# Expert stages: the tile product left in its PSUM bank, and the router's small tiles in PSUM

## The chip, the cores and the metric

One Trainium2 chip (trn2), one program on its 8 cores. Each core works on one of 8 inputs of 256 tokens by 256 features, with the same weights, and no core waits for another. The metric is the device time of the slowest core in microseconds (us). The kernel before takes 764.36 us, the median of 3 runs (762.69 to 764.71).

## The reference, cut to what matters

Eight blocks follow one another: attention, experts, retention, experts, attention, experts, a state-space scan, experts. The change touches only the four expert blocks. They are of two kinds, both in float32:

```python
# 16 experts, best 4 of them, width 176; a shared expert of width 704 behind a sigmoid gate (blocks 2 and 4)
probs = softmax(h @ router_w.T); top_vals, top_idx = top_k(probs, 4)
comb = top_vals / max(sum(top_vals), 1e-9), placed at top_idx
y = einsum('eni,eih->enh', silu(g) * u, w_down)          # g, u: h @ w_gate[e], h @ w_up[e]
out = einsum('enh,ne->nh', y, comb) + sigmoid(h @ sh_gate_w) * shared(h)
# 8 experts, best 2 of them, width 176; a shared expert of width 352, no gate (blocks 6 and 8)
mask = softmax(x @ gate_w.T) at its two best places
out = einsum('ned,ne->nd', (silu(x @ w1) * (x @ w3)) @ w2, mask) + shared(x)
```

## The kernel before, in words

`ffn_block` runs one expert block. All experts compute every token. The hidden columns, the shared expert's first, are cut into T tiles of 128: T = 28 with SHARED = 6 tiles of the shared expert, or T = 14 with SHARED = 3. The block works with features or hidden columns on the 128 partitions and the 256 tokens in the free dimension. float32 products are made of three matmuls of rounded parts (`pe_three`, L171 to L173): high by high, high by low, low by high. So whatever enters TensorE is first split into a high part (rounded copy, ScalarE) and a low part (value minus high).

For each tile t these steps follow, each on its engine in the order that the loops write down; semaphores tie the engines together:

- SP loads the tile's weights (384 KB) into a ring of 6 (L621), ScalarE makes `w_h` (`high`, L705), GpSimd (POOL) makes `w_l` (L178, 768 elements a partition) and so frees the ring slot.
- TensorE, `gate_up(t)`: 12 matmuls into the PSUM bank gu[t % 4], gate in its first half, up in its second. It waits for `w_l` and for the bank to be free (`wait_freed`): for a shared tile until the product was taken (`hidden_done`), for a routed one until `act_done`.
- ScalarE, `silu(t)` (L711): act_g in SBUF from the gate half.
- VectorE (DVE), `activate(t)`: act_g times the up half. For a shared tile the result is `hidden` in SBUF (L783), for a routed tile act_g (L786), and `weigh(t)` (L793) multiplies it with the tokens' shares, which TensorE has spread over the partitions by a one-hot matmul (`broadcast(t)`, L647) into one of two PSUM banks bcast, giving `hidden` in SBUF.
- ScalarE, `high_hidden(t)` (L717), then VectorE, `low_hidden(t)` (L798): the two parts of hidden.
- TensorE, `project(t)`: 6 matmuls that add into the two out banks; it waits for `hidden_low`.

The order on the engines is what the change touches. TensorE starts with gate_up of tiles 0 to 3; then, in step t, it does gate_up(t+4), broadcast(t+3) for routed steps, project(t). The first two broadcasts come in step SHARED-1, two more in step SHARED. ScalarE's step t is high_hidden(t+1), high(t+6), silu(t+4). VectorE's step t is weigh(t+2), low_hidden(t+1), activate(t+4). In the last four steps nothing is left of gate_up, silu and activate.

Ahead of these steps VectorE computes the router (L802 to L829): softmax, the best 8 of each token (`max`), `match_replace` to take them out (`rest`), the shares as a difference, and the shares in three bfloat16 parts (`split_share`, L826 to L829). These small instructions (8 to 34 elements) are strung between the first activates: best_of, activate(0), take_share, activate(1), low_hidden(0), activate(2), split_share, activate(3), then step 0 with low_hidden(1). All their tiles are in SBUF, except the logits. TensorE turns the parts (L695) in step SHARED-2, VectorE copies them to `shares` (L867). In the blocks of 16 experts VectorE also adds the gated shared part in step SHARED-1 (L861), for which project(SHARED) waits.

```python
def wait_freed(eng, t):                                   # L608
    if t < SHARED: eng.wait_ge(hidden_done, t + 1)
    else:          eng.wait_ge(act_done, t - SHARED + 1)
```

Of the kernel before, what the change touches and what calls it, by code (L numbers as in the profile page):

```python
# [15 lines left out]
F32 = mybir.dt.float32  # L16
# [544 lines left out]
def ffn_block(nc, sh, loads, following, tag, weights, experts, top, n_tiles, shared, gated):  # L561
# [24 lines left out]
    with ExitStack() as ctx:  # L586
# [6 lines left out]
        hidden = sb("hidden", [P, HIDDEN, S])  # L593
        hidden_h, hidden_l = sb("hidden_h", [P, HIDDEN, S], F32R), sb("hidden_l", [P, HIDDEN, S], F32R)
        logit, exps = sb("logit", [P, CT, R]), sb("exps", [P, CT, R])
        top1, total, inv, gate = sb("top1", [P, CT]), sb("total", [P, CT]), sb("inv", [P, CT]), sb("gate", [P, CT])
        probs, rest = sb("probs", [P, CT, E + pad]), sb("rest", [P, CT, E + pad])
        best = sb("best", [P, CT, 8])
        share, left = sb("share", [P, CT, E]), sb("left", [P, CT, E])
# [6 lines left out]
        logits = bcast[1][:, 0:CT * R].rearrange("p (j r) -> p j r", j=CT)  # L606
        turned = bcast[0][:, 0:S // 2].bitcast(BF16)
        block = ctx.enter_context(nc.Block())  # L608

        def wait_freed(eng, t):  # L610

            if t < SHARED:
                eng.wait_ge(hidden_done, t + 1)
            else:
                eng.wait_ge(act_done, t - SHARED + 1)
# [14 lines left out]
        def _(pe):  # L630
# [12 lines left out]
            def broadcast(t):  # L643
                k = t - SHARED
                if k >= 2:
                    pe.wait_ge(hidden_done, t - 1)
                nc.tensor.matmul(bcast[k % 2][:, 0:S], onehot[:, k * P:(k + 1) * P], shares[:, :],  # L647
                                 start=True, stop=True).then_inc(bcast_done, 1)
# [30 lines left out]
            for t in range(T):  # L679
# [7 lines left out]
                if t == SHARED:  # L687
                    broadcast(SHARED + 2)
                if t >= SHARED and t + 3 < T:
                    broadcast(t + 3)  # L690
# [9 lines left out]
        def _(act):  # L700
# [12 lines left out]
            def high_hidden(t):  # L713
                act.wait_ge(hidden_done, t + 1)
                if t >= HIDDEN:
                    act.wait_ge(down_done, t - HIDDEN + 1)
                nc.scalar.activation(hidden_h[:, t % HIDDEN, :], hidden[:, t % HIDDEN, :], ACT.Copy).then_inc(hidden_high, 1)  # L717
# [49 lines left out]
        def _(dve):  # L767
# [6 lines left out]
            def wait_hidden_slot(t):  # L774
                if t >= HIDDEN:
                    dve.wait_ge(hidden_high, t - HIDDEN + 1)
                    dve.wait_ge(hidden_low, t - HIDDEN + 1)

            def activate(t):
                dve.wait_ge(silu_done, t + 1)  # L780
                if t < SHARED:
                    wait_hidden_slot(t)
                    nc.vector.tensor_tensor(hidden[:, t % HIDDEN, :], act_g[:, t % BANKS, :], gu[t % BANKS][:, 1, :],  # L783
                                            ALU.mult).then_inc(hidden_done, 1)
                else:
                    nc.vector.tensor_tensor(act_g[:, t % BANKS, :], act_g[:, t % BANKS, :], gu[t % BANKS][:, 1, :],  # L786
                                            ALU.mult).then_inc(act_done, 1)

            def weigh(t):
                dve.wait_ge(bcast_done, t - SHARED + 1)  # L790
                dve.wait_ge(act_done, t - SHARED + 1)
                wait_hidden_slot(t)
                nc.vector.tensor_tensor(hidden[:, t % HIDDEN, :], act_g[:, t % BANKS, :], bcast[(t - SHARED) % 2][:, 0:S],  # L793
                                        ALU.mult).then_inc(hidden_done, 1)

            def low_hidden(t):
                dve.wait_ge(hidden_high, t + 1)
                nc.vector.tensor_tensor(hidden_l[:, t % HIDDEN, :], hidden[:, t % HIDDEN, :], hidden_h[:, t % HIDDEN, :].bitcast(F32),  # L798
# [54 lines left out]
            for t in range(T):  # L853
                if t >= SHARED - 1 and t + 2 < T:
                    weigh(t + 2)
                if t + 1 < T:
                    low_hidden(t + 1)
# [1520 lines left out]
```

## Time and profile before

| | |
|---|---|
| median of 3 runs | 764.36 us (762.69 to 764.71) |
| the profiled execution | 765.38 us |
| its span on the slowest core (core 2), which the views show | 763.0 us |
| spans of the other cores | core 3: 762.2 us, the rest 755.6 to 759.2 us |
| busy shares: TensorE matmul, VectorE, ScalarE, GpSimd | 90%, 70%, 61%, 56% |
| GpSimd in the state-space block, stretch 560 to 640 us | busy 72.0 of 80 us |
| first expert block, 16 experts | from 104 to 174 us on core 2 |
| second, 16 experts | 240 to 309 us |
| third, 8 experts | 466 to 509 us |
| fourth, 8 experts | 718 to 761 us |

The views come from one execution recorded by the hardware profiler. PE is TensorE, DVE VectorE, ACT ScalarE, POOL GpSimd. In a timeline a row is: start in us, duration in us, engine, line, operation, out<-in, sizes, count, and in brackets the idle time before it and who ended it; rows of like instructions that follow without a pause are merged. Matmuls overlap: one is listed with 0.28 us, but the next starts 0.12 us after it when the granted clock is full. PEclk is the granted TensorE clock, 1.00 being 2.4 GHz and 0.50 being 1.2 GHz. Most numbers below are of core 2, the slowest.

### The profile page before, as it was taken

The page shows a single profiled execution, that of the slowest core. Times are in us where ns is not written, and L with a number is a line of the kernel's source. Part 1 is how long each engine was busy: PE and PEld are TensorE (multiplying, and loading weights), DVE is VectorE, ACT ScalarE, POOL GpSimd, SP SyncE. Part 2 cuts the span into 40 slices and gives each one's busy share as a digit, 9 for nine tenths or more (in the row PEclk, how much of TensorE's full clock was granted, in tenths as well). Part 3 has the DMA queues.
Part 4 walks back from the last instruction along what each step waited for, and adds up shares of the span by engine and source line. Part 5 has one row for each costly group of instructions (what it writes and reads, how often), then busy time and mean ns, then how long its engine had stood idle before and what let it go on. Part 6 is the DMA issues. An engine that isn't in the chain of part 4 may idle for free. (4 is left out here: it accounts for less than half of the span.)

```text
span 763.0 us, 12982 instructions; the slowest of 8 cores (755.6 to 763.0 us)
## 1 busy us (share of the span) xinstructions
PE 688.2 (90%) x4458; PEld 593.5 (78%) x4458; DVE 537.8 (70%) x1016; ACT 467.5 (61%) x1131; POOL 428.2 (56%) x306
## 2 busy tenths in 40 slices
PE   3999999998988999779999998888599999999888
PEld 2888868995756999578988976876478878788688
DVE  2777767554524754578888775755899999999476
ACT  3655346652115665446656546447899999998344
POOL 2444256644114675546756526630578989898564
PEclk9899999999999999989999999899699999999989
DMA  6544025675002668002322602805336455653040
GB/s 189 169 147 125 2 78 172 187 232 163 1 1 57 173 188 274 12 0 71 104 71 70 178 3 77 219 13 148 115 88 103 102 104 100 101 100 67 24 142 15
DMA packets 31009, 79.82 MB, mean 105 GB/s; under 512 B 4465, under 2 KB 5873, under 8 KB 30594
## 3 DMA queue, kind: packets, MB, share of 16 engines
q1 hardware_dynamic: 30946, 79.01, 39.3%
q8 instruction: 36, 0.59, 0.3%
q14 instruction: 27, 0.22, 0.1%
HBM read 78.60 MB, written 0.39 MB: 104 GB/s over the span
## 5 line engine op out<-in xcount | busy, mean ns | idle before, releaser
L2079 POOL TENSOR_TENSOR ss_hc<-ss_state,ss_crow 128x1024 f32<-128x1024 f32 x64 | 148.9, 2354 | 46.7 <-DVE ss_state L2170 46.7
L178 POOL TENSOR_TENSOR f_w_l<-ffn_inputs,f_w_h 128x768 fp32r<-128x768 f32 x84 | 140.1, 1686 | 52.1 <-ACT f_w_h L705 52.0
L2170 DVE TENSOR_TENSOR_SCAN ss_state<-ss_decay,ss_dbu 128x1024 f32<-128x1024 f32 x64 | 141.8, 2268 | 0.3 <-issue 0.2
L1947 PE MATMUL ss_y<-ss_hc,ident 128*128 128x256 f32 x512 | 119.8, 385 | 6.8 <-DVE ss_rest L2109 5.8
L1947 PEld LDWEIGHTS ss_y<-ss_hc,ident 128*128 128x128 f32 x512 | 95.4, 193 | 19.3 <-issue 6.2
L2035 ACT ACTIVATE ss_decay<-ss_dt,ss_a_neg 128x256 f32<-128x256 f32 x256 | 106.7, 506 | 0.0
L171 PE MATMUL f_gu<-f_x_h,f_w_h 128*128 128x256 f32 x336 | 99.1, 295 | 3.0 <-POOL f_w_l L178 2.1
L172 PE MATMUL f_gu<-f_x_l,f_w_h 128*128 128x256 f32 x336 | 96.7, 288 | 0.0
L173 PE MATMUL f_gu<-f_x_h,f_w_l 128*128 128x256 f32 x336 | 96.5, 287 | 0.0
L705 ACT ACTIVATE f_w_h<-ffn_inputs 128x768 fp32r<-128x768 f32 x84 | 70.0, 845 | 9.1 <-PE f_out L173 8.4
L178 POOL TENSOR_TENSOR a_w_l<-attn_inputs,a_w_h 128x512 fp32r<-128x512 f32 (+1 forms) x32 | 63.0, 1971 | 22.3 <-ACT a_w_h L1526 17.7
L171 PEld LDWEIGHTS f_gu<-f_x_h,f_w_h 128*128 128x128 f32 x336 | 66.1, 197 | 5.4 <-POOL f_w_l L178 3.0
L2051 ACT ACTIVATE ss_scaled_u<-ss_uT,ss_bT 128x256 f32<-128x256 f32 x160 | 68.1, 506 | 0.0
L172 PEld LDWEIGHTS f_gu<-f_x_l,f_w_h 128*128 128x128 f32 x336 | 66.3, 197 | 0.0
L173 PEld LDWEIGHTS f_gu<-f_x_h,f_w_l 128*128 128x128 f32 x336 | 66.1, 197 | 0.0
L786 DVE TENSOR_TENSOR f_act_g<-f_act_g,f_gu 128x256 f32<-128x256 f32 x66 | 27.6, 419 | 51.7 <-ACT f_act_g L711 51.7
L171 PE MATMUL f_out<-f_w_h,f_hidden_h 128*128 128x256 f32 x168 | 54.3, 323 | 6.8 <-DVE f_hidden_l L798 6.8
L711 ACT ACTIVATE f_act_g<-f_gu 128x256 f32<-128x256 f32 x84 | 32.0, 381 | 42.7 <-PE f_gu L173 42.4
L798 DVE TENSOR_TENSOR f_hidden_l<-f_hidden,f_hidden_h 128x256 fp32r<-128x256 f32 x84 | 53.0, 631 | 1.2 <-ACT f_hidden_h L717 0.5
L717 ACT ACTIVATE f_hidden_h<-f_hidden 128x256 fp32r<-128x256 f32 x84 | 34.7, 413 | 27.9 <-DVE f_hidden L793 23.5
L1924 PE MATMUL ss_dbu<-ident,ss_scaled_u 128*128 128x128 f32 x320 | 42.9, 278 | 9.5 <-DVE ss_state L2170 9.1
L1924 PEld LDWEIGHTS ss_dbu<-ident,ss_scaled_u 128*128 128x128 f32 x320 | 36.1, 142 | 17.2 <-issue 11.1
(389 smaller groups left out, 1710.3 us busy)
## 6 DMA issues: line engine op xcount, KB each, us to landing
ffn_inputs<-in_f_w SPq DMA_DIRECT2D x84, 384.0 KB, 3.9
ss_crow<-ss_c_rows SPq DMA_DIRECT2D x64, 256.0 KB, 4.3
attn_inputs<-in_a_w SPq DMA_DIRECT2D x16, 640.0 KB, 4.8
attn_inputs<-in_a_w SPq DMA_DIRECT2D x16, 512.0 KB, 4.2
ffn_inputs<-in_f_hot SPq DMA_DIRECT2D x2, 704.0 KB, 10.4
attn_inputs<-in_rt_wqkvg SPq DMA_DIRECT2D x1, 1024.0 KB
attn_inputs<-in_rt_decay SPq DMA_DIRECT2D x1, 1024.0 KB, 9.9
attn_inputs<-in_rt_w_gate SPq DMA_DIRECT2D x1, 768.0 KB, 11.7
```

The lines of the kernel that those rows point to most:

```text
L171: nc.tensor.matmul(bank, highs[0], highs[1], start=start, stop=False, **kw)
L172: nc.tensor.matmul(bank, highs[0], lows[1], start=False, stop=False, **kw)
L173: return nc.tensor.matmul(bank, lows[0], highs[1], start=False, stop=stop, **kw)
L178: return nc.gpsimd.tensor_tensor(low, value, high.bitcast(F32), ALU.subtract)
L705: nc.scalar.activation(w_h[:, t % SPLITS, :], w[:, t % RING, :], ACT.Copy).then_inc(w_high, 1)
L798: nc.vector.tensor_tensor(hidden_l[:, t % HIDDEN, :], hidden[:, t % HIDDEN, :], hidden_h[:, t % HIDDEN, :].bitcast(F32), ALU.subtract).the ...
L1924: last = nc.tensor.transpose(dbu[k % SLOTS][:, i, kc, half * P:(half + 1) * P], scaled_u[:, turns(k) % 2, i, half, kc * P:(kc + 1) * P], s ...
L1947: last = nc.tensor.matmul(y[:, m, :], sh.ident[:, :], hc[:, k % DEEP, i, m, :], start=k == 0 and i == 0 and m == 0, stop=k == PAIRS - 1 an ...
L2035: last = nc.scalar.activation(decay[:, k % DEEP, i, m, :], dt[:, m, :], ACT.Exp, scale=a_neg[:, m, 2 * k + i:2 * k + i + 1])
L2051: last = nc.scalar.activation(scaled_u[:, turns(k) % 2, i, half, :], uT[:, half, :], ACT.Copy, scale=bT[:, half, 2 * k + i:2 * k + i + 1])
L2079: nc.gpsimd.tensor_tensor(hc[:, i, 0:n, :, :], state[:, i, 0:n, :, :], crow[:, k % CROWS, 0:n, :].rearrange("p (i a) t -> p i a t", a=1).b ...
L2170: nc.vector.tensor_tensor_scan(state[:, i, :, :, :].rearrange("p i k t -> p (i k t)"), decay[:, i, :, :, :].rearrange("p i k t -> p (i k t)"),
```

## The change

- `hidden` is no longer an SBUF tile. For a shared tile the product is written over the up half of its own bank gu[t % 4]; for a routed tile over the shares in its bank bcast[k % 2]. high_hidden and low_hidden read it there.
- Because the banks are held longer, `wait_freed` of a shared tile and the wait of `broadcast` are now for `hidden_low`. Broadcasts are issued one step later: broadcast(t+2) in step t, and none doubly in step SHARED.
- In VectorE's step low_hidden(t+1) now comes ahead of weigh(t+2). The waits for a free `hidden` slot go.
- exps, rest, share, left and total lie in the bank bcast[1], beside the logits. probs, best, inv, gate, parts stay in SBUF. No instruction reads two tensors from PSUM.

```diff
@@ -590,27 +590,31 @@
         w_h, w_l = sb("w_h", [P, SPLITS, GU + D], F32R), sb("w_l", [P, SPLITS, GU + D], F32R)
         x_h, x_l = sb("x_h", [P, KC, S], F32R), sb("x_l", [P, KC, S], F32R)
         act_g = sb("act_g", [P, BANKS, S])
-        hidden = sb("hidden", [P, HIDDEN, S])
         hidden_h, hidden_l = sb("hidden_h", [P, HIDDEN, S], F32R), sb("hidden_l", [P, HIDDEN, S], F32R)
-        logit, exps = sb("logit", [P, CT, R]), sb("exps", [P, CT, R])
-        top1, total, inv, gate = sb("top1", [P, CT]), sb("total", [P, CT]), sb("inv", [P, CT]), sb("gate", [P, CT])
-        probs, rest = sb("probs", [P, CT, E + pad]), sb("rest", [P, CT, E + pad])
-        best = sb("best", [P, CT, 8])
-        share, left = sb("share", [P, CT, E]), sb("left", [P, CT, E])
+        logit = sb("logit", [P, CT, R])
+        top1, inv, gate = sb("top1", [P, CT]), sb("inv", [P, CT]), sb("gate", [P, CT])
+        probs, best = sb("probs", [P, CT, E + pad]), sb("best", [P, CT, 8])
         parts = sb("parts", [P, CT, P], BF16)
         shares = sb("shares", [P, S], BF16)
         warm = sb("warm", [P, 1])
         gu = [ps(f"gu{i}", [P, 2, S]) for i in range(BANKS)]
         bcast = [ps(f"bcast{i}", [P, 2 * S]) for i in range(2)]
         out = [ps(f"out{j}", [P, D]) for j in range(CT)]
-        logits = bcast[1][:, 0:CT * R].rearrange("p (j r) -> p j r", j=CT)
+        routed = lambda i, n: bcast[1][:, 64 * i:64 * i + CT * n].rearrange("p (j r) -> p j r", j=CT)
+        logits, exps, rest, share, left = routed(0, R), routed(1, R), routed(2, E + pad), routed(3, E), routed(4, E)
+        total = bcast[1][:, 64 * 5:64 * 5 + CT]
         turned = bcast[0][:, 0:S // 2].bitcast(BF16)
+
+        def hidden(t):
+
+            return gu[t % BANKS][:, 1, :] if t < SHARED else bcast[(t - SHARED) % 2][:, 0:S]
+
         block = ctx.enter_context(nc.Block())
 
         def wait_freed(eng, t):
 
             if t < SHARED:
-                eng.wait_ge(hidden_done, t + 1)
+                eng.wait_ge(hidden_low, t + 1)
             else:
                 eng.wait_ge(act_done, t - SHARED + 1)
 
@@ -643,7 +647,7 @@
             def broadcast(t):
                 k = t - SHARED
                 if k >= 2:
-                    pe.wait_ge(hidden_done, t - 1)
+                    pe.wait_ge(hidden_low, t - 1)
                 nc.tensor.matmul(bcast[k % 2][:, 0:S], onehot[:, k * P:(k + 1) * P], shares[:, :],
                                  start=True, stop=True).then_inc(bcast_done, 1)
 
@@ -684,10 +688,8 @@
                     pe.wait_ge(*loads.onehot_in)
                     broadcast(SHARED)
                     broadcast(SHARED + 1)
-                if t == SHARED:
-                    broadcast(SHARED + 2)
-                if t >= SHARED and t + 3 < T:
-                    broadcast(t + 3)
+                if t >= SHARED and t + 2 < T:
+                    broadcast(t + 2)
                 project(t)
                 if t == SHARED - 2:
                     pe.wait_ge(parts_ready, 1)
@@ -714,7 +716,7 @@
                 act.wait_ge(hidden_done, t + 1)
                 if t >= HIDDEN:
                     act.wait_ge(down_done, t - HIDDEN + 1)
-                nc.scalar.activation(hidden_h[:, t % HIDDEN, :], hidden[:, t % HIDDEN, :], ACT.Copy).then_inc(hidden_high, 1)
+                nc.scalar.activation(hidden_h[:, t % HIDDEN, :], hidden(t), ACT.Copy).then_inc(hidden_high, 1)
 
             nc.scalar.activation(warm[:, :], sh.minus_half[:, 0:1], ACT.Exp)
             high(0)
@@ -771,16 +773,10 @@
             def wide(v, n):
                 return v.rearrange("p (j a) -> p j a", a=1).broadcast_to([P, CT, n])
 
-            def wait_hidden_slot(t):
-                if t >= HIDDEN:
-                    dve.wait_ge(hidden_high, t - HIDDEN + 1)
-                    dve.wait_ge(hidden_low, t - HIDDEN + 1)
-
             def activate(t):
                 dve.wait_ge(silu_done, t + 1)
                 if t < SHARED:
-                    wait_hidden_slot(t)
-                    nc.vector.tensor_tensor(hidden[:, t % HIDDEN, :], act_g[:, t % BANKS, :], gu[t % BANKS][:, 1, :],
+                    nc.vector.tensor_tensor(hidden(t), act_g[:, t % BANKS, :], gu[t % BANKS][:, 1, :],
                                             ALU.mult).then_inc(hidden_done, 1)
                 else:
                     nc.vector.tensor_tensor(act_g[:, t % BANKS, :], act_g[:, t % BANKS, :], gu[t % BANKS][:, 1, :],
@@ -789,13 +785,12 @@
             def weigh(t):
                 dve.wait_ge(bcast_done, t - SHARED + 1)
                 dve.wait_ge(act_done, t - SHARED + 1)
-                wait_hidden_slot(t)
-                nc.vector.tensor_tensor(hidden[:, t % HIDDEN, :], act_g[:, t % BANKS, :], bcast[(t - SHARED) % 2][:, 0:S],
+                nc.vector.tensor_tensor(hidden(t), act_g[:, t % BANKS, :], bcast[(t - SHARED) % 2][:, 0:S],
                                         ALU.mult).then_inc(hidden_done, 1)
 
             def low_hidden(t):
                 dve.wait_ge(hidden_high, t + 1)
-                nc.vector.tensor_tensor(hidden_l[:, t % HIDDEN, :], hidden[:, t % HIDDEN, :], hidden_h[:, t % HIDDEN, :].bitcast(F32),
+                nc.vector.tensor_tensor(hidden_l[:, t % HIDDEN, :], hidden(t), hidden_h[:, t % HIDDEN, :].bitcast(F32),
                                         ALU.subtract).then_inc(hidden_low, 1)
 
             def best_of():
@@ -851,10 +846,10 @@
             split_share()
             activate(3)
             for t in range(T):
+                if t + 1 < T:
+                    low_hidden(t + 1)
                 if t >= SHARED - 1 and t + 2 < T:
                     weigh(t + 2)
-                if t + 1 < T:
-                    low_hidden(t + 1)
                 if gated and t == SHARED - 1:
                     dve.wait_ge(down_done, SHARED)
                     for j in range(CT):
```

## Rows read from the trace of the kernel before

**Rows 1.** Timeline of TensorE, end of the first expert block (start, duration)
```profile
166.44 0.28 PE L647 MATMUL f_bcast<-f_shares,ffn_inputs 128*128 128x256 bf16 x1
...
168.71 0.28 PE L647 MATMUL f_bcast<-f_shares,ffn_inputs 128*128 128x256 bf16 x1
```

**Rows 2.** What TensorE waited for, whole span (total, times, longest)
```profile
PE f_out L171 <- DVE f_hidden_l L798: 6.8, 5, 2.6
```

**Rows 3.** Timeline of VectorE and GpSimd, start of the third expert block
```profile
466.80 14.60 POOL L178 TENSOR_TENSOR f_w_l<-ffn_inputs,f_w_h 128x768 fp32r<-128x768 f32 x8 [0.66 <-ACT f_w_h L705]
...
476.37 1.49 DVE L826 CAST f_parts<-f_share 128x16 bf16<-128x16 f32 x1
...
479.71 1.72 DVE L828 CAST f_parts<-f_left 128x16 bf16<-128x16 f32 x1
...
481.89 0.42 DVE L798 TENSOR_TENSOR f_hidden_l<-f_hidden,f_hidden_h 128x256 fp32r<-128x256 f32 x1
```

**Rows 4.** Timeline of TensorE, third expert block
```profile
479.46 0.28 PE L173 MATMUL f_gu<-f_x_h,f_w_l 128*128 128x256 f32 x1
482.36 0.58 PE L171 MATMUL f_out<-f_w_h,f_hidden_h 128*128 128x256 f32 x1 [2.62 <-DVE f_hidden_l L798]
...
486.72 0.65 PE L647 MATMUL f_bcast<-f_shares,ffn_inputs 128*128 128x256 bf16 x2
...
490.82 0.36 PE L171 MATMUL f_gu<-f_x_h,f_w_h 128*128 128x256 f32 x1
```

**Rows 5.** Windows, core 2: busy us of PE, PEld, DVE, ACT, POOL, then PEclk
```profile
482.00:488.00 6.00, 5.64 (x26) 5.39 (x27) 2.35 (x7) 0.35 (x2) 0.00 (x0) 0.50 0.85 233
734.00:740.00 6.00, 5.23 (x24) 4.98 (x25) 2.40 (x9) 0.00 (x0) 0.00 (x0) 0.52 0.37 122
```

**Rows 6.** The same window, core 3
```profile
482.00:488.00 6.00, 5.63 (x35) 5.48 (x36) 2.78 (x8) 0.90 (x2) 0.00 (x0) 0.72 0.87 245
```

**Rows 7.** Timeline of TensorE, GpSimd, ScalarE, start of the first expert block
```profile
105.23 9.13 POOL L178 TENSOR_TENSOR f_w_l<-ffn_inputs,f_w_h 128x768 fp32r<-128x768 f32 x6 [0.65 <-ACT f_w_h L705]
...
111.35 0.38 ACT L711 ACTIVATE f_act_g<-f_gu 128x256 f32<-128x256 f32 x1
...
115.25 0.39 PE L171 MATMUL f_out<-f_w_h,f_hidden_h 128*128 128x256 f32 x1 [0.67 <-DVE f_hidden_l L798]
...
118.27 0.39 PE L171 MATMUL f_out<-f_w_h,f_hidden_h 128*128 128x256 f32 x1 [0.61 <-DVE f_hidden_l L798]
```

**Rows 8.** Tile views of f_hidden, f_x_l and ss_dbu (min/median/max ns)
```profile
L798 DVE TENSOR_TENSOR f_hidden_l<-f_hidden,f_hidden_h x84: 410/419/1697, 114.8 to 758.6; 128x256 fp32r<-128x256 f32 x84
...
L836 DVE TENSOR_TENSOR f_x_l<-f_gu,f_x_h x8: 411/420/425, 105.7 to 720.0; 128x256 fp32r<-128x256 f32 x8
...
L2155 DVE TENSOR_TENSOR ss_dbu<-ss_u,ss_b_rows x24: 1214/1229/1230, 532.5 to 701.9; 128x1024 f32<-128x1024 f32 x24
```

**Rows 9.** Timeline of ScalarE and GpSimd, third expert block
```profile
487.65 0.42 ACT L717 ACTIVATE f_hidden_h<-f_hidden 128x256 fp32r<-128x256 f32 x1 [7.49 <-DVE f_hidden L793]
487.97 0.83 ACT L705 ACTIVATE f_w_h<-ffn_inputs 128x768 fp32r<-128x768 f32 x1
...
488.88 3.86 POOL L178 TENSOR_TENSOR f_w_l<-ffn_inputs,f_w_h 128x768 fp32r<-128x768 f32 x2 [7.48 <-ACT f_w_h L705]
```

**Rows 10.** Timeline of VectorE, ScalarE, TensorE, last tiles of the first block
```profile
169.99 0.42 DVE L798 TENSOR_TENSOR f_hidden_l<-f_hidden,f_hidden_h 128x256 fp32r<-128x256 f32 x1
170.32 0.42 DVE L793 TENSOR_TENSOR f_hidden<-f_act_g,f_bcast 128x256 f32<-128x256 f32 x1
...
171.22 0.42 DVE L798 TENSOR_TENSOR f_hidden_l<-f_hidden,f_hidden_h 128x256 fp32r<-128x256 f32 x1
...
170.78 0.42 ACT L717 ACTIVATE f_hidden_h<-f_hidden 128x256 fp32r<-128x256 f32 x1 [0.25 <-DVE f_hidden L793]
...
172.60 0.28 PE L173 MATMUL f_out<-f_w_h,f_hidden_l 128*128 128x256 f32 x1
```

**Rows 11.** What TensorE waited for on core 3, whole span
```profile
PE f_out L171 <- DVE f_hidden_l L798: 6.5, 4, 2.6
```

## The prediction

> **What bounds the kernel now.** I first read the timeline of TensorE inside an expert block, late, where every engine has settled. One tile is 12 + 6 + 1 = 19 matmuls and one tile follows the other after 168.71 - 166.44 = 2.27 us [rows 1], which is 0.12 us a matmul without a hole. There TensorE is the bound, and nothing that VectorE saves can show. So the second view is the list of what TensorE waited for. On core 2 it waited 6.8 us in 5 places for the low part of hidden, at most 2.6 us at once [rows 2]; the change can only give back such waits and what hangs on them.
>
> Third, the timelines around the waits. In the third block (8 experts) GpSimd works without pause from 466.80 to 481.40 on eight weight tiles, 1.83 us each. The casts of 16 elements that make up the router's parts take 1.49 and 1.72 us of VectorE in that time [rows 3]. Such an instruction cannot need that long: it sits out a GpSimd instruction. L827 between them goes the same way, so low_hidden(1), queued behind, starts at 481.89 instead of some 5 us earlier. TensorE had issued its last matmul of gate_up(5) at 479.46 and starts project(1) at 482.36 [rows 4]. The tile view shows the same on L798: median 419 ns, worst 1697 [rows 8].
>
> Fourth, the windows. After this hole the granted clock is 0.50 for 482 to 488 and TensorE gets through only some 26 matmuls in 6 us; in the fourth block it is 0.52 after the same hole [rows 5]. In the first block the holes of 0.67 and 0.61 us [rows 7] are not followed by such a stretch.
>
> **Which instructions are stalled.** The kernel before has a natural comparison. L836 does what L798 does, a difference into a rounded tile, but takes one operand from PSUM: 411 to 425 ns in all 8 cases, some in the middle of a GpSimd instruction. L2155, with one operand in PSUM and its result in PSUM too, needs 1214 to 1230 ns in all 24 cases, in a block where GpSimd is nearly always busy; 1024 elements against 256 explain the length [rows 8]. The stalled ones have all their operands in SBUF. After the change each stalled kind has an operand in PSUM, so I take L798 at 0.42 us always and the router's small ones at 0.17 to 0.2.
>
> One rule speaks against this. The Trainium skill, VectorE: DVE Perf Modes, section on the TRN2 errata, gives a fixed cost of 58 cycles for VectorE instructions from SBUF and 120 from PSUM, 65 ns more for each. The rows do not show it at this size (419 against 420 ns, rows 8), so the sum goes by the rows. By the rule the two dependent lows at the end of each block would add 0.13 us, about 0.5 us in all.
>
> **Gains, core 2.**
> 1. The large holes in blocks three and four: from 479.58 (479.46 + 0.12) to 482.36 is 2.78 us; the fourth block's wait has the same length (it is one of the 5). 2 x 2.78 = 5.6 us. The three casts and differences take 5.0 us (1.49, 1.72 and L827 between them from 477.9 to 479.7) and should take 0.6, so low_hidden(1) starts by 477.5 and ends by 477.9. gate_up(5) starts at 479.58 - 12 x 0.12 = 478.1, so its bank wait, now for hidden_low, costs nothing either.
> 2. The half clock behind them. 26 matmuls should take 3.1 us and keep TensorE busy for 5.6; with the tail past 488 I take 2.7 us a block, 5.4 us in two [rows 5]. This needs the clock to stay at 2.4 GHz when the hole goes, for which rows 7 speak.
> 3. The first block's two holes. An idle time of 0.67 is a delay of 0.83, since the matmul before it is listed 0.16 us beyond the next possible start; together 0.83 + 0.77 = 1.6 us. The second block has what is left of rows 2, 6.8 - 2 x 2.62 - 1.28 = 0.3 us, a delay of 0.44. Sum 2.0 us.
>
> **Costs.**
> 4. Banks held longer at the start: gate_up(4) waits for low_hidden(0). This is the closest race. Its weights' low part is the fifth of GpSimd's six, 105.23 + 5 x 1.52 = 112.8. ScalarE's silu(1) ends at 111.73 [rows 7]; behind it come, on VectorE, the end of take_share, activate(1) and low_hidden(0), two of 0.42 and some 0.3 of small ones: 112.9. Cost 0 to 0.1 us, taken as 0, hidden by GpSimd; later tiles have over 0.5 us to spare. The router's chain runs while VectorE would otherwise wait for silu(0) and silu(1), so its small writes to PSUM, for which I allow up to 0.05 us more each (the rows of L836 and L2155 spread over 0.02 each), lie under that; without the cover they would cost 8 x 0.05. ScalarE's exponential into PSUM has no row: between 0.1 us less and 0.1 more, by its 0.38 and 0.42 for one size in rows 7 and 9, under the same cover.
> 5. Broadcasts one step later, steady state. weigh, high and low of tile t+2 now have to fit between broadcast(t+2) and broadcast(t+4), two tiles or 4.5 us. They need 0.31 + 0.46 + 0.44 + 0.42 plus one activate, about 2 us. Cost 0. The order low ahead of weigh in step SHARED-1 delays L861 in the 16-expert blocks by 0.3 us, but gate_up(11) then waits for its weights as it does now: 0.
> 6. A wait uncovered in blocks three and four. From the first broadcast at 486.72 a chain runs to high_hidden(3) at 487.65, high(8) at 487.97, GpSimd at 488.88 and gate_up(8) at 490.82: 4.1 us [rows 4, 9]. At full clock it is 3.9 (a shorter matmul at its head), while TensorE's own work in between, 27 matmuls, is 3.3. Today the half clock hides this. 0.6 us a block, 1.2 us.
> 7. The end of every block. In the last four steps no gate_up lies between the projects, and the broadcast that weigh waits for now comes a step later and itself waits for a low part. I follow the first block's end. broadcast(25) goes out at 168.71 [rows 1]; weigh(25) 0.31 later at 169.02; activate(27) 169.36; high_hidden(25) 169.47; low 169.88; weigh(26) 170.22. From here the links of the last tiles of now apply [rows 10]: weigh to high 0.46 (170.32 to 170.78), high to low 0.44 (to 171.22), shortened to 0.41 because ScalarE reads PSUM as in its 0.38 us silu, and 0.33 from one VectorE start to the next (169.99 to 170.32). So low(26) 171.09, weigh(27) 171.42, high(27) 171.88, low(27) 172.29 to 172.71. project(27) starts at 172.76 and its last matmul at 173.46, against 172.60 in the kernel before: 0.86 us, in four blocks 3.4 us. Bounds: 0 if weigh(27) could run ahead of low(26), which the order forbids; 1.3 if every link grows by 0.1.
>
> **Sum.** 5.6 + 5.4 + 2.0 - 1.2 - 3.4 = 8.4 us, so core 2 goes to 754.6. Core 3 has a span of 762.2 us but less to win. Its clock in the same window is 0.72 [rows 6], so about 0.6 us less in each of two blocks, and it waits in 4 places, not 5 [rows 11], so the second block's 0.4 is missing: about 7 us, 755.2. It or one like it becomes the slowest. The span falls by 763.0 - 755.2 = 7.8 us; the profiled execution takes 765.38, 2.4 more than its span, and gives 757.6. It lay 1.0 above the median of 764.36. Forecast for the median: **756.7 us**, 1.0% faster.
>
> **Rivals.**
> - *The clock falls all the same.* Point 2 is then lost: TensorE still has pauses of 0.3 us between gate_ups at the start of an 8-expert block (GpSimd's 1.83 us against 1.44 of matmuls), the 0.6 us of point 6 comes just there, and the new waits of point 7 make more. For it: the whole loss is clock, not waiting. Against: the first block has two holes of 0.6 us within 4 us at clock 1.00. Core 2 would gain 3.0 us and the median be 761.4 us. 16%. With a dearer end of the blocks in addition (1.3 each) it would be 763.2, no measurable change.
> - *Slower: the stall stays with the instruction, wherever its operands are.* If VectorE, writing to PSUM while reading one tile from SBUF, still sits behind GpSimd, nothing of 1 to 3 is won, and the bank wait now bites: gate_up(5), which today runs from 478.1 while low_hidden(1) is late, would start only behind it, 12 x 0.12 = 1.4 us more in each of four blocks, and the 3.4 us of point 7 come on top: 764.4 + 9.2 = 773.6 us. It decides as soon as low_hidden(1) ends later than project(0). Against it stand the rows of L836 and L2155. 5%.
> - *Only the big holes are won.* Other waits (w_l, the shared part) fill the 2.0 us of the first two blocks, and the ends cost 1.3: 756.7 + 2.0 + 1.8 = 760.5 us. 12%.
>
> **How the numbers follow.** Forecast 67%, the three rivals 16, 5 and 12%. Low end: the end of a block costs half of what I take (1.7 us back) and the second block starts at full clock with 1.1 us more to win: 753.7. High end: the first rival, 761.5. No change means within 0.3%, 2.3 us, about what a measurement of this kernel can tell: above 762.1. That takes the worse part of the first and third rival, 7%; slower is the second rival, with 1% for a clock that falls elsewhere, 6%; faster is 87%.
>
> **What would show it.** L798 within 410 to 425 ns in all 84 cases, and no small router instruction above 0.3 us. TensorE's wait for f_hidden_l falls from 6.8 us to about 1 us a block at its end and to nothing at its start. PEclk 1.00 in the 12 us after project(0) of blocks three and four. The first block, from first gate_up to last project, shortens by 0.7 us, the second gets up to 0.5 longer, the third and fourth about 4.1 shorter on core 2. A gate_up with a wait for w_l of 0.6 us just behind the first broadcasts. Wrong: L798 still up to 1.7 us, or PEclk 0.50 with no hole before it, or a steady tile above 2.27 us.

## The result, and the profile after

The changed kernel takes 756.52 us (median of 4 runs, 755.24 to 756.79), the kernel before 764.54 us (4 runs, 762.69 to 765.37): a ratio of 0.9895, 95% interval 0.9874 to 0.9917, 1.05% faster. The profiled execution took 756.79 us, 2.2 more than its span.

| | before | after |
|---|---|---|
| span of the slowest core | 763.0 (core 2) | 754.6 (core 1) |
| spans of all cores | 755.6 to 763.0 | 750.3 to 754.6 |
| core 2, first / second expert block | 65.69 / 65.68 | 65.87 / 66.30 |
| core 2, third / fourth expert block | 38.82 / 38.85 | 34.76 / 34.77 |
| core 2, from second to third block | 160.88 | 158.61 |
| third and fourth block, all cores | 36.72 to 38.85 | 34.76 to 34.80 |

A block is counted from the start of its first gate_up matmul to the start of its last project matmul, here and below. On the chips of the experiments many runs were disturbed in some cores, so the numbers below come from the runs and cores that were not, and from the block durations; where no whole run was undisturbed, no whole time is given.

The list of waits of core 2 (total us, times, longest), which answers to [rows 2, 11]:

```profile
PE f_gu L171 <- POOL f_w_l L178: 2.7, 5, 0.7
...
PE f_out L171 <- DVE f_hidden_l L793: 1.8, 8, 0.2
```

6.8 us in 5 waits have become 1.8 us in 8, none above 0.2 us; the 8 are two at the end of each of four blocks. Timeline of VectorE and GpSimd in the third block, which answers to [rows 3]:

```profile
465.95 14.47 POOL L178 TENSOR_TENSOR f_w_l<-ffn_inputs,f_w_h 128x768 fp32r<-128x768 f32 x8 [0.66 <-ACT f_w_h L707]
...
473.91 0.17 DVE L821 CAST f_parts<-f_bcast 128x16 bf16<-128x16 f32 x1
...
474.11 0.18 DVE L822 TENSOR_TENSOR f_bcast<-f_bcast,f_parts 128x16 f32<-128x16 f32 x1
...
474.33 0.17 DVE L823 CAST f_parts<-f_bcast 128x16 bf16<-128x16 f32 x1
...
474.54 0.17 DVE L824 TENSOR_TENSOR f_parts<-f_bcast,f_parts 128x16 bf16<-128x16 f32 x1
...
475.72 0.42 DVE L793 TENSOR_TENSOR f_hidden_l<-f_gu,f_hidden_h 128x256 fp32r<-128x256 f32 x1
```

GpSimd works without pause here too, and the router's four instructions of 16 elements go through in 0.17 to 0.18 us each in the middle of it. low_hidden(1) starts at 475.72, before gate_up(5) does. The timeline of TensorE, which answers to [rows 4]:

```profile
478.73 0.28 PE L171 MATMUL f_out<-f_w_h,f_hidden_h 128*128 128x256 f32 x1
...
481.06 0.39 PE L651 MATMUL f_bcast<-f_shares,ffn_inputs 128*128 128x256 bf16 x2
...
484.17 0.28 PE L173 MATMUL f_out<-f_w_h,f_hidden_l 128*128 128x256 f32 x1
484.94 0.38 PE L171 MATMUL f_gu<-f_x_h,f_w_h 128*128 128x256 f32 x1 [0.49 <-POOL f_w_l L178]
...
486.48 0.28 PE L651 MATMUL f_bcast<-f_shares,ffn_inputs 128*128 128x256 bf16 x1
...
488.75 0.28 PE L651 MATMUL f_bcast<-f_shares,ffn_inputs 128*128 128x256 bf16 x1
```

project(1) starts at 478.73, where its turn comes. What is left is one wait of 0.49 us ahead of gate_up(8), right behind the first broadcasts. Late in the stretch a tile still takes 488.75 - 486.48 = 2.27 us, as in [rows 1]. The windows that answer to [rows 5] (busy us of PE, PEld, DVE, ACT, POOL, then PEclk, DMA share, GB/s):

```profile
480.00:486.00 6.00, 5.51 (x47) 5.21 (x46) 3.10 (x9) 3.68 (x8) 3.38 (x3) 1.00 0.73 155
732.00:738.00 6.00, 5.51 (x46) 5.22 (x45) 3.21 (x10) 3.90 (x9) 6.00 (x4) 1.00 0.01 3
```

47 and 46 matmuls in 6 us at clock 1.00, where there were 26 and 24 at 0.50 and 0.52 (the windows lie 2 us earlier, as the blocks do). Last, the tile view of f_hidden_h (min/median/max ns), which answers to [rows 8] and, for ScalarE, to the 0.42 in [rows 9]:

```profile
L719 ACT ACTIVATE f_hidden_h<-f_bcast x66: 383/385/397, 127.8 to 749.4; 128x256 fp32r<-128x256 f32 x66
L793 DVE TENSOR_TENSOR f_hidden_l<-f_bcast,f_hidden_h x66: 415/424/425, 128.2 to 749.8; 128x256 fp32r<-128x256 f32 x66
L719 ACT ACTIVATE f_hidden_h<-f_gu x18: 378/378/388, 112.2 to 725.4; 128x256 fp32r<-128x256 f32 x18
L793 DVE TENSOR_TENSOR f_hidden_l<-f_gu,f_hidden_h x18: 415/417/420, 113.1 to 725.8; 128x256 fp32r<-128x256 f32 x18
```

### The profile page after: what moved, and what is told of

It is laid out like the page before. It is cut to its first block and busy times, and to the rows that moved or that the text cites. A ratio compares the mean times of both kernels' runs of the same rounds, so it can differ in the third digit from the quotient of the medians.

```text
span 754.6 us, 12914 instructions; the slowest of 8 cores (750.3 to 754.6 us)
## 1 busy us (share of the span) xinstructions
PE 682.9 (91%) x4458; PEld 589.2 (78%) x4458; DVE 506.5 (67%) x1016; ACT 467.6 (62%) x1131; POOL 425.5 (56%) x306
## 5 line engine op out<-in xcount | busy, mean ns | idle before, releaser
L178 POOL TENSOR_TENSOR f_w_l<-ffn_inputs,f_w_h 128x768 fp32r<-128x768 f32 x84 | 137.0, 1646 | 44.9 <-ACT f_w_h L707 44.9
L788 DVE TENSOR_TENSOR f_bcast<-f_act_g,f_bcast 128x256 f32<-128x256 f32 x66 | 28.2, 427 | 50.6 <-PE f_bcast L651 50.6
L172 PE MATMUL f_out<-f_w_l,f_hidden_h 128*128 128x256 f32 x168 | 47.3, 282 | 0.0
L173 PE MATMUL f_out<-f_w_h,f_hidden_l 128*128 128x256 f32 x168 | 47.3, 282 | 0.0
```

The source lines that it names most:

```text
L172: nc.tensor.matmul(bank, highs[0], lows[1], start=False, stop=False, **kw)
L173: return nc.tensor.matmul(bank, lows[0], highs[1], start=False, stop=stop, **kw)
L178: return nc.gpsimd.tensor_tensor(low, value, high.bitcast(F32), ALU.subtract)
```

## The experiments

Twelve experiments ran, with eight kernels besides the changed one; three of them are repeats, and one is the changed kernel again. Diffs marked "to before" start from the kernel before, "to after" from the changed one.

### The two halves of the change, each alone

The change has two halves that can be made apart. The first (to before) puts only the router's tiles in PSUM; hidden, its banks, the broadcasts and the order stay:

```diff
...
-        share, left = sb("share", [P, CT, E]), sb("left", [P, CT, E])
...
+        routed = lambda i, n: bcast[1][:, 64 * i:64 * i + CT * n].rearrange("p (j r) -> p j r", j=CT)
+        logits, exps, rest, share, left = routed(0, R), routed(1, R), routed(2, E + pad), routed(3, E), routed(4, E)
...
```

> Router tiles in PSUM, hidden still in SBUF with the old banks and order. Theory (the holes of the 8-expert blocks come from the router's casts queued ahead of low_hidden(1), and the end of a block pays for the banks held longer): no hole in blocks three and four, PEclk 1.00 behind them, both blocks 33.9 us from first gate_up to last project against 34.8 of the change, no waits at the ends; low_hidden still stalls up to 1.7 us. The first two blocks 65 to 65.7. About 753.5 us, so faster than the whole change. Rival (the product in PSUM is what wins): low_hidden, still stalled, keeps a hole of over 1 us and the half clock; 760 or more.

Measured: 754.20 and 754.08 us, ratio to before 0.9867 (0.9837 to 0.9897). Third and fourth block 34.06 to 34.09 us on all 8 cores, no hole, no half clock. So this half alone gives all the large gains. The first block takes 63.89 to 63.91 us on the five cores whose clock is at 1.00 from its start, and 65.03 to 65.13 on the others. The tile view of f_hidden_l, core 2:

```profile
L798 DVE TENSOR_TENSOR f_hidden_l<-f_hidden,f_hidden_h x84: 418/422/1561, 110.7 to 743.7; 128x256 fp32r<-128x256 f32 x84
```

low_hidden is still stalled now and then, up to 1.56 us, but TensorE's list of waits has no line for f_hidden_l any more: VectorE is early enough to stand such a stall once the router's chain is not late.

The second (to before) is the rest of the change, with the router's tiles back in SBUF:

```diff
+        def hidden(t):
+            return gu[t % BANKS][:, 1, :] if t < SHARED else bcast[(t - SHARED) % 2][:, 0:S]
...
-                eng.wait_ge(hidden_done, t + 1)
+                eng.wait_ge(hidden_low, t + 1)
...
```

> The product in PSUM with its banks and order, router tiles back in SBUF. Theory: the casts stall as before, low_hidden(1) ends at about 480.7 instead of 482.3, but gate_up(5) now waits for it, so project(1) of the third block comes at 482.2 as before, with the half clock; in the first two blocks gate_up(4) waits for low_hidden(0), 1.0 to 1.5 us lost, 0.6 of them kept; the ends cost 3.4. About 768 us (766 to 770), slower than before. Rival (the product in PSUM is what wins): 758 to 760.

Measured: 770.29 to 772.04 us in four runs, ratio 1.0089 (1.0067 to 1.0112): slower. Wait list and timeline, core 2, third block:

```profile
PE f_gu L171 <- DVE f_hidden_l L793: 10.6, 4, 3.7
```

```profile
477.10 1.78 DVE L822 TENSOR_TENSOR f_left<-f_share,f_parts 128x16 f32<-128x16 f32 x1
...
478.91 1.74 DVE L823 CAST f_parts<-f_left 128x16 bf16<-128x16 f32 x1
...
480.69 1.72 DVE L824 TENSOR_TENSOR f_parts<-f_left,f_parts 128x16 bf16<-128x16 f32 x1
...
482.67 0.41 DVE L793 TENSOR_TENSOR f_hidden_l<-f_gu,f_hidden_h 128x256 fp32r<-128x256 f32 x1
...
483.22 0.55 PE L171 MATMUL f_gu<-f_x_h,f_w_h 128*128 128x256 f32 x1 [3.72 <-DVE f_hidden_l L793]
```

The three casts and differences take 5.2 us, low_hidden(1) comes at 482.67, and now it is gate_up(5) that waits for it (3.72 us), for its bank. The third and fourth block take 40.0 to 41.3 us. This is the mechanism of the slower rival, which the other half of the change keeps away. My size was off, and the whole came out above my 766 to 770 us: the first block came to 68.7 us on seven cores, three above before, where I had left 0.6. Three more small instructions on SBUF tiles (L806, L808, L818) take 0.95, 1.28 and 1.47 us there. They take as long in the kernel before, but here gate_up(4) waits behind them, 2.26 us.

### Which router tiles it takes

To before, share and left alone in PSUM:

```diff
-        share, left = sb("share", [P, CT, E]), sb("left", [P, CT, E])
...
+        routed = lambda i, n: bcast[1][:, 64 * i:64 * i + CT * n].rearrange("p (j r) -> p j r", j=CT)
+        logits, share, left = routed(0, R), routed(3, E), routed(4, E)
```

> The kernel before with only share and left in PSUM. Theory (the casts L826 and L828 and the difference L827 alone make the hole of blocks three and four): no hole and no half clock there, both blocks 34.1 us as with all router tiles moved; the first two 65 to 65.7, since total and the gate still stall in SBUF; about 755 us. Rival (all router tiles are needed): a hole of at least 0.5 us stays in blocks three and four, 757 or more.

> The kernel before with two router tiles alone, share and left, in PSUM, timed for the whole kernel. Theory (the stall in the small all-SBUF operations ahead of a hole is the gain, and two tiles take it away): third and fourth block 33.9 us each, first 64.4 (from the half clock) to 65.1, second 65.1, no half clock behind the router; whole kernel 753 to 755 us, ratio 0.986. Rival (the other small operations on SBUF still stall in some executions): a third or fourth block of 34.5 or more on some core and 757 or more.

Third and fourth block 33.83 to 33.88 us on all cores in both profiles, a little under the 34.07 with all the tiles moved; no hole, no half clock. The first of the two has no whole time; the second has one, 753.79 us, beside 763.68 to 765.52 us of the kernel before on the same chip. One run has no interval. Tile views of f_parts, f_rest and f_hidden_l, core 2 (min/median/max ns):

```profile
L826 DVE CAST f_parts<-f_bcast x4: 160/168/181, 113.2 to 720.0; 128x32 bf16<-128x32 f32 x2, 128x16 bf16<-128x16 f32 x2
L827 DVE TENSOR_TENSOR f_bcast<-f_bcast,f_parts x4: 183/191/199, 113.5 to 720.2; 128x32 f32<-128x32 f32 x2, 128x16 f32<-128x16 f32 x2
L828 DVE CAST f_parts<-f_bcast x4: 175/183/191, 113.7 to 720.4; 128x32 bf16<-128x32 f32 x2, 128x16 bf16<-128x16 f32 x2
```

```profile
L821 DVE TENSOR_TENSOR f_bcast<-f_probs,f_rest x4: 397/602/810, 110.9 to 716.9; 128x32 f32<-128x32 f32 x2, 128x16 f32<-128x16 f32 x2
```

```profile
L798 DVE TENSOR_TENSOR f_hidden_l<-f_hidden,f_hidden_h x84: 412/421/1732, 111.9 to 744.8; 128x256 fp32r<-128x256 f32 x84
```

The casts and the difference on share and left are at 160 to 199 ns; low_hidden, all in SBUF, still reaches 1732 ns, and nothing waits for it. L821, which writes share, tells which operand counts: its result is in PSUM here, but both inputs (probs, rest) are still in SBUF, and it takes 397 to 810 ns, as in the kernel before (391 to 800). With all router tiles moved, and so rest too, it takes 178 to 197. The opposite case is L813, the shared expert's gate: there only the input (exps) moves to PSUM, the result stays in SBUF, and 1.28 us become 0.16. So it is an input in PSUM that takes the stall away, not the result. The tiles that this kernel leaves in SBUF cost something in the 16-expert blocks: the first takes 64.41 and 64.44 us on the two cores at full clock, 0.5 more than with all router tiles moved.

### Does the half clock come from the hole?

To before, matmuls that do nothing useful fill the hole ahead of project(1) in the blocks of 8 experts; five of them, then three:

```diff
+                if not gated and t == 1:
+                    pe_stay_busy(nc, sh, bcast[0][:, :], sh.xT, 5)
                 project(t)
```

> The kernel before, with 5 idle products of 0.43 us on TensorE ahead of project(1) in the 8-expert blocks, where it would wait 2.8 us anyway. Theory (the half clock follows the hole): project(1) starts when it did, PEclk stays 1.00 behind it; the blocks take 36.7 us (36.6) each instead of 36.7 to 38.8, about 4 us less on core 2; median 760 to 761. Rival (the clock falls for another reason, such as the thin start of the block): clock and time as before, 764.5.

```profile
477.45 4.45 PE L193 MATMUL f_bcast<-xT,ident 128*128 128x512 f32 x10
```

One such product of 512 columns stands in the trace as two records: 10 in 4.45 us. Five are longer than the hole that they fill by some 1.5 us, and the blocks came to 38.11 to 38.16 us, where I had expected 36.7; the whole kernel took 762.62 and 764.73, no difference that can be told. The clock stayed, though, on all cores. With three:

> As the filled hole, with 3 idle products instead of 5. The first fill showed two passes of 0.43 us for a product, 4.3 us for five, longer than the hole of 2.8 us; three are 2.6 us and fit. Theory (without a hole the clock stays): PEclk 1.00 behind it and both blocks 36.6 to 36.7 us on every core, against 36.7 to 38.8 before and 38.14 with five; about 761 us (760 to 762). Rival (only a fill that runs right up to project(1) holds the clock): half clock in some cores, 763 or more.

```profile
478.27 2.73 PE L193 MATMUL f_bcast<-xT,ident 128*128 128x512 f32 x6
481.06 0.39 PE L171 MATMUL f_out<-f_w_h,f_hidden_h 128*128 128x256 f32 x1
```

Six records in 2.73 us end right ahead of project(1). This kernel has no whole time. Both blocks take 36.71 to 36.76 us on all 8 cores, where before had 36.72 to 38.85. Before's own cores at 36.72 are thus those with the hole and without the half clock, and the half clock costs the others up to 38.85 - 36.72 = 2.1 us a block, the 2.7 of point 2 less the 0.6 of point 6 that it hides.

To after, the hole put back with seven reductions on VectorE ahead of low_hidden(1):

```diff
+                if not gated and t == 0:
+                    for n in range(7):
+                        nc.vector.tensor_reduce(idle[:, n, :], sh.xT[:, :, :], AX, ALU.max)
```

> The change, with 7 needless reductions of 512 elements (about 0.6 us each) on VectorE ahead of low_hidden(1) in the 8-expert blocks. Theory (half clock follows a hole of 2.8 us or more): a hole of about 3 us ahead of gate_up(5), and PEclk 0.50 for some 5 us behind it on most cores: blocks three and four take 37.7 us for the hole and up to 40.5 with the clock; 764 to 768 us. Rival (the clock does not depend on the hole): 37.7 us each with PEclk 1.00, 762.3 us.

Measured: 765.26 us (10 runs), ratio 1.0022 (1.0008 to 1.0036). All cores have the same hole in the third block, 3.25 us from matmul to matmul. Windows of core 7, then of core 6, around and behind it:

```profile
474.00:478.00 4.00, 1.25 (x6) 1.28 (x7) 3.26 (x7) 0.70 (x1) 2.65 (x2) 0.74 0.72 227
478.00:482.00 4.00, 4.00 (x21) 3.91 (x21) 0.72 (x2) 0.39 (x1) 0.00 (x0) 0.50 0.89 264
```

```profile
478.00:482.00 4.00, 1.80 (x15) 1.83 (x16) 2.72 (x6) 0.25 (x2) 2.12 (x2) 1.00 0.57 181
482.00:486.00 4.00, 4.00 (x36) 3.90 (x36) 1.90 (x5) 1.47 (x4) 0.00 (x0) 1.00 0.77 184
```

Core 7 falls to 0.50 (block of 40.63 us), core 6 stays at 1.00 with the same idle time (37.98), as do five more; core 5 lies between (39.49). In the fourth block all eight lose some 1.4 us to the clock. The kernel before shows the same: the hole is 2.90 to 2.92 us from matmul to matmul in its third and fourth block on all 8 cores, and behind 5 of these 16 holes the clock stayed at 1.00. So a hole was there whenever the clock fell in these blocks, and the clock never fell with the hole filled or gone, but it does not fall behind every hole of that length. What decides it was not found.

### The end of the blocks

To after, weigh(T - 1) ahead of low_hidden(T - 2):

```diff
-                if t + 1 < T:
+                if t + 1 < T and t != T - 3:
                     low_hidden(t + 1)
...
+                if t == T - 3:
+                    low_hidden(t + 1)
```

> The change, with one edit: in step T-3 VectorE does weigh(T-1) ahead of low_hidden(T-2). Theory (the end of a block pays for a chain weigh, high, low, weigh, high, low in VectorE's order): low(T-1) ends 0.7 us earlier, each block is 0.7 us shorter, 2.8 in all: 753.7 us. Rival (the end pays for the later broadcasts or dearer PSUM accesses, not for the order): less than 0.2 us a block, 756 us.

754.21 and 753.32 us, ratio to before 0.9862 (0.9831 to 0.9893). The third and fourth block take 34.25 to 34.33 us, 0.49 less than after; I had expected 0.7.

Then, to after, the last four products of a block in the gate-and-up banks, which are free by then, with before's order for those tiles:

```diff
-            return gu[t % BANKS][:, 1, :] if t < SHARED else bcast[(t - SHARED) % 2][:, 0:S]
+            return gu[t % BANKS][:, 1, :] if t < SHARED or t >= T - 4 else bcast[(t - SHARED) % 2][:, 0:S]
...
-                    pe.wait_ge(hidden_low, t - 1)
+                    pe.wait_ge(hidden_done if t - 2 >= T - 4 else hidden_low, t - 1)
...
```

> The change, but the products of the last four tiles go into their gu banks, which no gate_up wants any more, so the last broadcasts and VectorE's last steps keep the order of the kernel before. Theory: the end costs nothing, every block 0.86 us shorter than with the change (third and fourth 33.9), 753.1 us. Rival (in-place products are dearer in themselves): less than half of it, 755 or more.

> The kernel with the last four products in the gu banks again, for undisturbed runs: blocks three and four 33.9 us; 3.4 us below the change, 752.5 to 753.5 us. Rival (the end was not worth 0.86 us a block): 755.

> The change with the last four products of a block in the gate-and-up banks and the old order at its end, timed for the whole kernel. Theory (the change pays about 0.86 us at the end of each of four blocks and this gives it back): blocks of 33.9, first 64.1 to 65.1, second 65.1, whole kernel 753 us, ratio 0.985, 3 us under the change. Rival (other waits outside the blocks take it back): 755 to 757, as the change.

In all three profiles both blocks take 33.88 to 33.93 us, 0.86 under after. From the last gate_up matmul to the last project matmul a block takes 4.01 us in before, 4.92 in after and 4.05 here. The last of the three timings has one whole time, 750.40 us (before on the same chip: 763.68 to 765.52), the fastest of the study, some 14 us under before and 6 under the change; again one run, without an interval. The four ends explain 3.5 of these 6 us; the rest was not traced.

### The change once more, on another chip

> The change unaltered, beside the others on this chip: 755 to 757 us, blocks three and four 34.8 us on every core.

Third and fourth block 34.74 to 34.80 us on all cores, cores 0 to 3 with spans of 751.5 to 753.3 us: these block durations are the same on both chips. There is no whole time from this one.

## Why the prediction was right, and where it was not

The forecast was 756.7 us, the result 756.52. Core 2 was to go to 754.6 and went to 754.0. By its steps:

1. *The large holes.* Gone on all cores. Shown by the rows of VectorE above and by the two halves: it is the router's tiles that remove them.
2. *The half clock.* Gone, PEclk 1.00 in both windows. The size for core 2 held: points 1, 2, 6 and 7 together gave 4.0 us a block (2.78 + 2.7 - 0.6 - 0.86), measured 38.82 - 34.76 = 4.06 and 4.08. But "it follows the hole" was too simple, as the hole put back shows, and cores of before that had the hole alone gained 1.95.
3. *The first two blocks.* **This step failed on core 2**: 2.0 us were to come from them, less 1.7 for their ends. The first block became 0.18 us longer instead of 0.74 shorter, the second 0.62 longer instead of 0.42. Split at the last gate_up matmul, core 2 gained 0.72 us in the first block (61.67 to 60.95), where 1.6 were taken, and 0.29 in the second (61.67 to 61.38), where 0.44 were taken. The first block of after on core 2 starts at the half clock for longer, its matmuls 0.21 us apart until about 110.4 and 0.12 after that:

```profile
109.94 0.41 PE L173 MATMUL f_gu<-f_x_h,f_w_l 128*128 128x256 f32 x1
110.15 0.41 PE L171 MATMUL f_gu<-f_x_h,f_w_h 128*128 128x256 f32 x1
...
111.98 0.28 PE L173 MATMUL f_gu<-f_x_h,f_w_l 128*128 128x256 f32 x1
112.10 0.28 PE L171 MATMUL f_gu<-f_x_h,f_w_h 128*128 128x256 f32 x1
```

   Before, all cores took 65.66 to 65.71 us, whichever clock they started at, since the holes behind took up the difference. After, the clock at the start shows: 65.02 us on core 3, which reached the full clock sooner (0.66 less; I had said 0.7), and 65.86 to 66.04 on the seven others. On core 3 the first block's gain up to the last gate_up matmul is 1.58 us (61.67 to 60.09), the 1.6 of the prediction. I had costed core 2 as if its start at the full clock were given. Why the second block gained 0.29 and not 0.44 was not found.
4. *gate_up(4) behind low_hidden(0).* Cost 0, as taken: TensorE's list of waits has no gate_up that waits for f_hidden_l. With the router's tiles in SBUF this race is lost (68.7 us).
5. *Broadcasts one step later.* Cost 0: the steady tile is 2.27 us.
6. *The wait ahead of gate_up(8).* There, 0.49 us of idle time, 0.77 from start to start against 0.12: 0.65 us, taken as 0.6. The kernel before with three filling matmuls, whose clock stays at 1.00, has it too (0.69 from start to start), so the half clock had hidden it, as the prediction says.
7. *The end of a block.* Two waits, 0.49 and 0.52 us from start to start (TensorE, third block, core 2):

```profile
500.27 0.28 PE L173 MATMUL f_out<-f_w_h,f_hidden_l 128*128 128x256 f32 x1
500.76 0.39 PE L171 MATMUL f_out<-f_w_h,f_hidden_h 128*128 128x256 f32 x1 [0.21 <-DVE f_hidden_l L793]
...
501.46 0.28 PE L173 MATMUL f_out<-f_w_h,f_hidden_l 128*128 128x256 f32 x1
501.98 0.39 PE L171 MATMUL f_out<-f_w_h,f_hidden_h 128*128 128x256 f32 x1 [0.23 <-DVE f_hidden_l L793]
```

   From the last gate_up matmul to the last project matmul a block takes 4.92 us instead of 4.01 on core 2, 0.91 more, taken as 0.86. The listed waits come to 1.8 / 4 = 0.45 us a block, where the prediction had about 1.

The sum for core 2 was 8.4 us in the blocks; they gave 209.04 - 201.70 = 7.3. That the span still fell by 9.0 is due to something that the prediction did not have. The stretch from the second block to the third, whose code is not touched, fell by 2.3 us on core 2 and from 159.55 - 160.91 to 157.36 - 158.87 over the cores. One instruction explains most of it. Timeline of VectorE and GpSimd in the attention stage, core 2, before:

```profile
391.92 0.29 DVE L1694 TENSOR_TENSOR a_slot_w<-a_exps,a_inv 128x128 f32<-128x128 f32 x1
392.35 0.61 DVE L1705 SCALAR_TENSOR_TENSOR a_og<-a_o_bank,a_rms,a_gate 128x128 f32<-128x128 f32 x2
...
395.08 2.36 POOL L178 TENSOR_TENSOR a_w_l<-attn_inputs,a_w_h 128x1024 fp32r<-128x1024 f32 x1 [1.25 <-ACT a_w_h L1526]
...
395.15 2.84 DVE L1656 TENSOR_TENSOR a_qk<-a_cosed,a_swapped 128x512 f32<-128x512 f32 x1
```

and after:

```profile
393.37 0.29 DVE L1689 TENSOR_TENSOR a_slot_w<-a_exps,a_inv 128x128 f32<-128x128 f32 x1
393.58 0.60 DVE L1700 SCALAR_TENSOR_TENSOR a_og<-a_o_bank,a_rms,a_gate 128x128 f32<-128x128 f32 x2
...
396.37 0.68 DVE L1651 TENSOR_TENSOR a_qk<-a_cosed,a_swapped 128x512 f32<-128x512 f32 x1
...
396.53 2.75 POOL L178 TENSOR_TENSOR a_w_l<-attn_inputs,a_w_h 128x1024 fp32r<-128x1024 f32 x1 [1.25 <-ACT a_w_h L1521]
```

It is a race. Before, GpSimd's product part starts 0.07 us ahead of VectorE's a_qk, which has all its operands in SBUF and sits it out: 2.84 us. After, VectorE starts 0.16 ahead and takes 0.68, and it is GpSimd that ends later (2.75 against 2.36). All 8 cores of before show the first, all 8 of after the second. From this a_qk to the next (404.54 and 404.09 us) it is 9.39 us before and 7.72 after: 1.67 of the 2.27 us are lost in this step. Another 0.23 go in the step ahead of it (from 387.18 and 388.63), and 0.36 in the last step of the stage (436.62 to 444.69 against 436.14 to 443.85), whose cause was not traced. The Trainium skill, SBUF — State Buffer, section "SBUF: two separate sides", says that VectorE with two SBUF inputs and a GpSimd instruction that reads SBUF exclude each other, and that the one that starts first has the shared ports to its end; the trace agrees, with these numbers. In the profiles of all kernels, those with hidden in PSUM have the short form on all 8 cores, those with hidden in SBUF the long one, with one exception: the kernel with three filling matmuls has the short form on one core, where a_og came 1.16 us behind a_slot_w. That exception speaks for the moment of the start, not for where the tiles lie. The rows show where VectorE loses the start: a_og comes 0.43 us behind a_slot_w before and 0.21 after, though all that it waits for is done in both, and the rest of the chain follows with that difference. All profiles with the long form have this idle time of 0.14 to 0.16 us ahead of a_og, on all cores but that one, and none with the short form has it. What causes it stays open: with hidden in SBUF the addresses of later tiles and the waits in VectorE's program differ too, and no kernel tells these apart.

The expert blocks of core 2 gave 1.1 us less than the sum, the stretch between them 2.3 more, and the first block began 0.5 us later: 9.0 us instead of 8.4. The total came out this close by such offsets, which is luck; the third and fourth block, where most of the gain lies, came out by their own steps. Two of the prediction's own sums are slightly off: 757.6 less 1.0 is 756.6 and not 756.7, and its low end, 1.7 and 1.1 under that, is 753.9 and not 753.7. The rule of the Trainium skill that was weighed in the prediction (VectorE: DVE Perf Modes, section on the TRN2 errata) did not show: low_hidden has a median of 417 and 424 ns from PSUM against 419 from SBUF, not 65 more.

The rivals: the clock did not fall all the same (34.77 us where that needed 37.5). The stall did not stay with the instruction. But the slower rival's mechanism is real, and half of the change alone runs into it. The third, only the big holes won, is the nearest to what the expert blocks did on core 2: of the 2.0 us of point 3 it takes away all, and 1.1 us of them were in truth missing.

What the steps did not ask is which half of the change does the work. The router's tiles alone give 754.1 us. The products in PSUM cost 4 x 0.91 = 3.6 us at the ends of blocks, of which the third and fourth block get 0.2 each back ahead of the last gate_up matmul (34.77 us against 34.07 with the router's tiles alone). They also went with the shorter stretch between the second and third block (157.4 to 158.9 us, against 159.6 to 161.7 with the router's tiles alone), which may be no merit of theirs. The change is a gain with a part in it that costs.

## What to carry to other kernels

Where short VectorE instructions show many times their usual duration while GpSimd runs, look at whether all their inputs are in SBUF, and move the input tiles of the chain that is late (a result in PSUM did not help L821); the long instructions behind it may need nothing. When a change has halves that can be made apart, cost and run each: here the half that looked like the main one was slower alone. A block whose pace was set by a hole hides the clock at its start, so after the hole is gone compare cores that start at the same clock.

## What was not expected of the hardware

- The same idle time of 3.25 us was followed by the half clock on core 7 and not on core 6 of one execution, both at 1.00 before it.
- A start 0.07 us behind GpSimd's instead of 0.16 ahead of it made an instruction of VectorE take 2.84 instead of 0.68 us, on all 8 cores alike.
- ScalarE's copy with rounding of 128x256 takes 378 to 385 ns (medians) from PSUM and 411 from SBUF; the Trainium skill, VectorE: DVE Perf Modes, section on the TRN2 errata, has a smaller fixed cost for ScalarE from PSUM, and the trace agrees in sign, 26 to 33 ns.
- low_hidden with its operands in SBUF was stalled for up to 1.73 us in kernels where nothing waited for it: the stall is common, and only its place decides the price.
